# 94 of the 240 pair units by Strassen's seven products, each interleaved with a plain unit, and the elementwise work spread over a third engine

## What was changed

Rows of five or more pairs (first fields 0 to 10) now go in turns. After one or two turns of a plain unit alone, each turn is a plain unit beside a unit by Strassen's products: 47 in each block, 94 in all. A Strassen unit takes its four 128x128 weight blocks and the four 128x512 blocks of the first field, and makes seven products of three matmuls, in Winograd's form with four sums of weights (S1 to S4) and four of the field (T1 to T4). Four of the seven accumulate one after another in one PSUM bank; ScalarE copies the bank out after each of the first three, and VectorE adds the other banks to the copies and then multiplies by the second field in 512-column pieces. GpSimd now makes the weight sums and the remainders of all weights, and adds the bias of the plain units; ScalarE adds that of the Strassen units. The plain units have half the PSUM they had (two chunks), three staging buffers for six, and two weight buffers for three. The weights are laid out by blocks on the host, fields 0 and 1 share one slot, and the last unit is no longer cut into pieces. In the diff the removed lines, most helpers of SyncE, ScalarE and VectorE, and empty lines are left out.

```diff
+WARMERS = 20
 HI, LO = 0, 1
+PRODUCTS = ((HI, HI), (HI, LO), (LO, HI))
 ROWS = FIELDS - 1
+SHORTEST = 5
+T1, T2, T3, T4 = 0, 1, 2, 3
+R1, P2_BANK, P5_BANK = 0, 2, 3
 
 
 class Unit:
...
+def periods(row):
+    pairs = FIELDS - 1 - row_field(row)
+    return (pairs - 1) // 2 if pairs >= SHORTEST else 0
...
...
+        t_raw = sbuf("t_raw", [P, 2, BANK], F32)
+        t_split = sbuf("t_split", [P, 2, 4, BANK], F32R)
+        w_raw = sbuf("w_raw", [P, 2, 4, P], F32)
+        w_plain = sbuf("w_plain", [P, 2, 2, 4, P], F32R)
+        ws_raw = sbuf("ws_raw", [P, 2, 4, P], F32)
+        s_raw = sbuf("s_raw", [P, 3, P], F32)
+        c11 = sbuf("c11", [P, 2, BANK], F32)
+        c21 = sbuf("c21", [P, BANK], F32)
+        c12 = sbuf("c12", [P, 2, BANK], F32)
+        c22 = sbuf("c22", [P, 2, BANK], F32)
+        sums = ctx.enter_context(nc.psum_tensor("sums", [P, CHUNKS, COLS], F32))
+        parts = ctx.enter_context(nc.psum_tensor("parts", [P, 4, BANK], F32))
...
+            def store_plain(u, m):
+                o = CHUNKS * u.n + m
+                sp.wait_ge(biased, o + 1)
+                sp.dma_start(out_cols[:, u.pair, m, block_cols(u.blk)], staged[:, o % STAGES]
+                             ).then_inc(stored[o % STAGES], 16)
...
+            def store_late(turn):
+                store_plain(turn.plain, 1)
+                u = turn.strassen
+                if u:
+                    sp.wait_ge(s_biased, 4 * u.n + 4)
+                    sp.dma_start(out_cols[:, u.pair, 0, block_tile(u.blk, 1)], c12[:, u.n % 2]
+                                 ).then_inc(c12_stored[u.n % 2], 16)
 
             load_weights(0)
...
+            for turn in TURNS:
+                row, u, s = turn.row, turn.plain, turn.strassen
+                if u.n + 2 < len(PLAIN):
+                    load_weights(u.n + 2)
+                if turn.before:
+                    store_late(turn.before)
+                if turn is TURNS[1]:
+                    load_strassen_weights(0)
+                    load_strassen_weights(1)
+                if s and s.n + 2 < len(STRASSEN):
+                    load_strassen_weights(s.n + 2)
+                store_plain(u, 0)
+                if s:
+                    store_early(s)
...
+            def plain(turn, m, t):
+                u = turn.plain
+                if m == 0 and t == 0:
+                    pe.wait_ge(w_lo_ready, u.n + 1)
+                if t == 0 and u.n > 0:
+                    pe.wait_ge(multiplied, CHUNKS * (u.n - 1) + m + 1)
+                if turn.first and m == 0:
+                    pe.wait_ge(x_lo_ready, TILES * turn.row + t + 1)
+                for c in range(CHUNKS):
+                    for w, x in PRODUCTS:
+                        mm = pe.matmul(sums[:, m, tile(t)], w_plain[:, u.n % 2, w, PLAIN_BLOCK[m][c]],
+                                       x_split[:, turn.row % 2, x, c, tile(t)],
+                                       start=(c == 0 and w == HI and x == HI), stop=(c == CHUNKS - 1 and w == LO))
+                if t == TILES - 1:
+                    mm.then_inc(plain_done, 1)
+            def product(bank, weights, samples, opens, closes, done):
+                for w, x in PRODUCTS:
+                    mm = pe.matmul(parts[:, bank], w_strassen[:, w, weights], samples(x),
+                                   start=(opens and w == HI and x == HI), stop=(closes and w == LO),
+                                   skip_group_check=True)
+                mm.then_inc(done, 1)
...
+            def first_product(s, row):
+                pe.wait_ge(a11_lo_ready, s.n + 1)
+                if s.n >= 2:
+                    pe.wait_ge(s_multiplied, 4 * (s.n - 2) + 2)
+                product(R1 + s.n % 2, A11, x_part(row, 0, 0), True, False, chain_done)
...
+            for turn in TURNS:
+                row, s = turn.row, turn.strassen
+                coming = turn.starts()
+                if s is None:
+                    plain(turn, 0, 0)
+                    plain(turn, 0, 1)
+                    plain(turn, 1, 0)
+                    if coming:
+                        first_product(coming, row)
+                    plain(turn, 1, 1)
+                    continue
+                chain = R1 + s.n % 2
+                t_rows = TROWS.index(row)
+                plain(turn, 0, 0)
+                pe.wait_ge(s123_lo_ready, s.n + 1)
+                if turn.period == 0:
+                    pe.wait_ge(t_lo_ready, 4 * t_rows + 1)
+                pe.wait_ge(copied, 3 * s.n + 1)
+                product(chain, S2, t_part(T2), False, False, chain_done)
+                plain(turn, 1, 0)
+                if turn.period == 0:
+                    pe.wait_ge(t_lo_ready, 4 * t_rows + 2)
+                if s.n > 0:
+                    pe.wait_ge(c12_added, s.n)
+                product(P5_BANK, S1, t_part(T1), True, False, side_done)
+                if turn.period == 0:
+                    pe.wait_ge(t_lo_ready, 4 * t_rows + 3)
+                pe.wait_ge(copied, 3 * s.n + 2)
+                product(chain, S3, t_part(T3), False, False, chain_done)
+                plain(turn, 0, 1)
+                pe.wait_ge(a12_lo_ready, s.n + 1)
+                if s.n > 0:
+                    pe.wait_ge(c11_added, s.n)
+                product(P2_BANK, A12, x_part(row, 1, 0), True, True, side_done)
+                if turn.period == 0:
+                    pe.wait_ge(t_lo_ready, 4 * t_rows + 4)
+                pe.wait_ge(copied, 3 * s.n + 3)
+                product(chain, A22, t_part(T4), False, True, chain_done)
+                if coming:
+                    first_product(coming, row)
+                plain(turn, 1, 1)
+                pe.wait_ge(s4_lo_ready, s.n + 1)
+                pe.wait_ge(c22_added, s.n + 1)
+                product(P5_BANK, S4, x_part(row, 1, 1), False, True, side_done)
...
+            def round_weights(n):
+                act.wait_ge(w_landed[n % 2], 16 * (n // 2 + 1))
+                if n >= 2:
+                    act.wait_ge(plain_done, CHUNKS * (n - 1))
+                nc.scalar.copy(w_plain[:, n % 2, HI], w_raw[:, n % 2]).then_inc(w_hi_ready, 1)
...
+            def copy_p1(s):
+                act.wait_ge(chain_done, 4 * s.n + 1)
+                if s.n >= 2:
+                    act.wait_ge(c11_stored[s.n % 2], 16 * (s.n // 2))
+                nc.scalar.copy(c11[:, s.n % 2], parts[:, R1 + s.n % 2]).then_inc(copied, 1)
...
+            for turn in TURNS:
+                u, s = turn.plain, turn.strassen
+                coming = turn.starts()
+                if s is None:
+                    if u.n > 0 and u.n + 1 < len(PLAIN):
+                        round_weights(u.n + 1)
+                    if splits_next(turn):
+                        round_row(turn.row + 1, 0)
+                        round_row(turn.row + 1, 1)
+                    if turn is TURNS[PREPARE]:
+                        round_a11(0)
+                        round_s123(0)
+                    if coming:
+                        copy_p1(coming)
+                    if turn.first and periods(turn.row):
+                        round_t(turn.row, T3)
+                        round_t(turn.row, T4)
+                    if next_has_t(turn):
+                        round_t(turn.row + 1, T2)
+                        round_t(turn.row + 1, T1)
+                    continue
+                copy_u2(s)
+                if turn.period > 0:
+                    add_bias(turn.before.strassen, 4, 0, c12[:, (s.n - 1) % 2])
+                if splits_next(turn):
+                    round_row(turn.row + 1, 0)
+                if s.n + 1 < len(STRASSEN):
+                    round_a11(s.n + 1)
+                round_a12(s.n)
+                round_s4(s.n)
+                if next_has_t(turn):
+                    round_t(turn.row + 1, T2)
+                copy_u3(s)
+                if next_has_t(turn):
+                    round_t(turn.row + 1, T1)
+                if splits_next(turn):
+                    round_row(turn.row + 1, 1)
+                if s.n + 1 < len(STRASSEN):
+                    round_s123(s.n + 1)
+                if u.n + 1 < len(PLAIN):
+                    round_weights(u.n + 1)
+                if coming:
+                    copy_p1(coming)
+                add_bias(s, 1, 0, c11[:, s.n % 2])
+                add_bias(s, 2, 1, c21[:])
+                add_bias(s, 3, 1, c22[:, s.n % 2])
+                if turn.last:
+                    add_bias(s, 4, 0, c12[:, s.n % 2])
+        @block.gpsimd
+        def _(pool):
+            def low_weights(n):
+                pool.wait_ge(w_hi_ready, n + 1)
+                nc.gpsimd.tensor_tensor(w_plain[:, n % 2, LO], w_raw[:, n % 2],
+                                        w_plain[:, n % 2, HI].bitcast(F32), ALU.subtract).then_inc(w_lo_ready, 1)
+            def sum_weights(n):
+                pool.wait_ge(ws_landed[n % 2], 16 * (n // 2 + 1))
+                if n > 0:
+                    pool.wait_ge(s123_lo_ready, n)
```

(166 more changed lines are left out.)

337 lines of the change are left out of this document (205 added, 132 removed).

## The computation

```python
BATCH, NUM_FIELDS, EMBED = 2048, 16, 256        # 120 pairs
row_idx, col_idx = np.triu_indices(NUM_FIELDS, k=1)
p = emb_inputs[:, row_idx]                      # [2048, 120, 256]
q = emb_inputs[:, col_idx]
out = jnp.einsum('bpe,pef->bpf', p, weight) * q + bias
```

## Baseline

| what | before |
|---|---|
| median of the timed runs | 1333.02 us |
| profiled execution's own time | 1334.79 us |
| its span in the trace | 1333.0 us |
| mean granted TensorE clock | 0.997 of full speed |
| PE busy | 1318.4 us, 99% of the span |
| VectorE busy | 793.1 us, 59% |
| ScalarE busy | 736.4 us, 55% |
| GpSimd busy | 0.2 us, 4 instructions |
| HBM read, written | 96.59 MB, 251.66 MB |

### Profiler output for the unedited kernel

One profiled execution on the slowest core, in us unless ns is written; L12 is line 12 of the kernel. 1 busy time (PEld: TensorE's weight loads), 2 busy tenths in 40 slices (PEclk: granted clock), 3 DMA queues, 4 the chain that ended last, 5 costly groups with the idle time before them and its releaser, 6 DMA issues.

```text
span 1333.0 us, 14953 instructions
## 1 busy us (share of the span) xinstructions
PE 1318.4 (99%) x5780; PEld 1087.5 (82%) x5780; DVE 793.1 (59%) x782; ACT 736.4 (55%) x782; POOL 0.2 (0%) x4
## 2 busy tenths in 40 slices
PE   8999999999999999999999999999999999999998
PEld 6888888888888888887878888888888888888887
DVE  4666666566565656554666666665565656565554
ACT  4656655555555555554565656555555555555554
POOL 0000000000000000000000000000000000000000
PEclk8999999999999999999999999999999999999999
DMA  7888777777777776668767888777776777666665
GB/s 245 296 289 277 284 275 263 253 273 263 248 265 251 269 251 237 244 241 320 276 238 283 275 288 282 273 263 268 256 268 246 266 251 273 238 241 245 239 244 222
DMA packets 113014, 349.25 MB, mean 262 GB/s; under 512 B 12080, under 2 KB 12208, under 8 KB 112944
## 3 DMA queue, kind: packets, MB, share of 16 engines
q1 hardware_dynamic: 112944, 348.30, 74.0%
HBM read 96.59 MB, written 251.66 MB: 261 GB/s over the span
## 4 chain that ended last, share of the span: by engine, by line
PE 93%; DMA 2%; DVE 2%; ACT 2%; issue 1%; SPq 0%; DVEq 0%; ACTq 0%
PE sums L184 93%; DMA w_raw<-wt 2%; DVE staged L263 1%; ACT staged L227 1%; DVE x_split L242 1%; ACT w_split L198 0%; ACT x_split L210 0%; SPq L130 0%; SPq L143 0%; SPq L122 0%; SPq L138 0%; SPq L148 0%; DVE w_split L234 0%; DVEq L262 0%; ACTq L206 0%
## 5 line engine op out<-in xcount | busy, mean ns | idle before, releaser
L184 PE MATMUL sums<-x_split,w_split 128*128 128x512 f32 x5760 | 1311.4, 390 | 8.6 <-DVE x_split L242 6.9
L184 PEld LDWEIGHTS sums<-x_split,w_split 128*128 128x128 f32 x5760 | 1082.2, 188 | 237.7 <-issue 12.9
L227 ACT ACTIVATE staged<-staged,biases 128x1024 f32<-128x1024 f32 (+1 forms) x481 | 551.0, 1151 | 555.8 <-DVE staged L263 555.5
L263 DVE TENSOR_TENSOR staged<-sums,fields 128x1024 f32<-128x1024 f32 (+1 forms) x481 | 575.3, 1217 | 75.9 <-PE sums L184 75.3
L234 DVE TENSOR_TENSOR w_split<-w_raw,w_split 128x512 fp32r<-128x512 f32 x240 | 166.3, 693 | 448.9 <-ACT w_split L198 448.9
L198 ACT CAST w_split<-w_raw 128x512 fp32r<-128x512 f32 x240 | 145.6, 607 | 34.2 <-DMA w_raw<-wt 33.6
L242 DVE TENSOR_TENSOR x_split<-fields,x_split 128x1024 fp32r<-128x1024 f32 x60 | 70.9, 1222 | 10.5 <-ACT x_split L210 10.5
L210 ACT CAST x_split<-fields 128x1024 fp32r<-128x1024 f32 x60 | 59.9, 1045 | 2.8 <-DMA fields<-xt 2.8
L170 PE MATMUL sums<-zeros 128*128 128x512 f32 x20 | 7.1, 531 | 1.4 <-DVE zeros L246 1.4
L170 PEld LDWEIGHTS sums<-zeros 128*128 128x128 f32 x20 | 5.3, 273 | 2.8 <-DVE zeros L246 1.4
L198 ACT ACT_TABLE_LOAD x1 | 1.3, 1283 | 0.7 <-PEq L280 0.7
## 6 DMA issues: line engine op xcount, KB each, us to landing
out<-staged SPq DMA_DIRECT2D x479, 512.0 KB, 2.9
w_raw<-wt SPq DMA_DIRECT2D x240, 256.0 KB, 3.8
fields<-xt SPq DMA_DIRECT2D x31, 1024.0 KB, 6.9
fields<-xt SPq DMA_DIRECT2D x2, 512.0 KB, 5.6
out<-staged SPq DMA_DIRECT2D x2, 256.0 KB, 2.8
biases<-bt SPq DMA_DIRECT2D x1, 120.0 KB, 12.3
```

Of the source, the lines that this page charges most:

```text
L184: mm = pe.matmul(sums[:, o % SLOTS, tile(t)], w_split[:, u.n % WBUFS, w, c, P * m:P * (m + 1)], x_split[:, u.row % 2, x, c, tile(t)], star ...
L227: nc.scalar.activation(staged[:, o % STAGES, cols], staged[:, o % STAGES, cols], ACTF.Identity, bias=biases[:, column:column + 1]).then_in ...
L263: nc.vector.tensor_tensor(staged[:, o % STAGES, cols], sums[:, o % SLOTS, cols], fields[:, u.j, m, cols], ALU.mult).then_inc(multiplied, 1)
```

## Forecast, written ahead of the run

TensorE was taken to bound the kernel from end to end: 1333.0 us less 64.2 us of saved matmuls gives 1268.8 us, plus 25 us of waits makes 1294 us, between 1270 and 1338.

## Measured

Change in run time: +7.9%.

The change makes the kernel slower: 1437.92 us in the median of four runs (1437.35 to 1439.3) against 1333.17 us before, a ratio of 1.0786 with a 95% interval of 1.0767 to 1.0804. It is 104.8 us above the kernel before, where 39 us less were forecast.

What follows compares the result with a forecast made beforehand.

Steps and rivals of the forecast that it cites:

- The saving: On TensorE, 94 Strassen units need 21 matmuls where plain ones need 24: 282 fewer at 227.7 ns, 64.2 us.
- the allowance for waits: Between matmuls: 0.15 us in each of 94 turns (14 us) and 0.5 us at each of 22 rows (11 us).
- floor of 1268.8 us: Whole kernel: 1333.0 us before less the 64.2 us of saved matmuls, with no waits added.
- the 5 to 10 that I gave it: GpSimd's work per turn: about 5 us at VectorE's and ScalarE's prices, about 10 us at twice those.
- the nine instructions that I counted: VectorE per turn: two multiplies of 1217 ns and seven half-size operations, about 7 us of a 10.25 us turn.
- all half-size operations: Seven VectorE operations per turn, each put between half of 1217 ns and the 693 ns of the 512-column subtraction.
- The way to the other side that I named: GpSimd, or VectorE behind it, paces turns at 11.2 us: 94 turns lose 89 us, about 1358 us; slower given 0.15.

## Review

### Why the prediction was wrong

The change was forecast at 1294 us, faster, and took 1437.9.

**The saving was right.** 282 matmuls at 227.7 ns are 64.2 us, and the trace has exactly 282 fewer. The granted clock of TensorE was 0.990 of full speed in the mean, against 0.997 before: 43 matmuls, around waits of 2.5 to 5.7 us, fell into stretches at the lower level (1.2 GHz) and started some 427 ns apart. That cost 9 us, against 3 us before. What failed is what lay between the matmuls.

**The step that failed is the allowance for waits.** I took a turn to be safe because no engine's sum of work passes its 10.25 us of matmuls, and allowed 0.15 us of waits in each of 94 Strassen turns and 0.5 us at each of 22 row starts, 25 us in all, above a floor of 1268.8 us. Measured, the time is 169 us above that floor: the turns stand 174 us above their matmuls, 117 us of it in the Strassen turns (1.24 us each) and 57 us in the plain ones. In a Strassen turn GpSimd was busy for 9.7 us, at the upper end of the 5 to 10 that I gave it, and VectorE for 9.5, where I had about 7: the nine instructions that I counted took 8.5, and the rest is mostly work on the fields, which I left out of a turn's sum. Both sums stay under 10.25 us, and bounded nothing.

**The main cause is a loop through three engines**, from the product with weight block A12 to the same product a turn later: 11.39 us where it was read off, for 10.25 us of matmuls. VectorE adds that product to the output block C11, makes three 512-column multiplications and then that of the plain unit's second chunk; GpSimd adds the chunk's bias, makes four weight sums and a remainder, and only then the remainder of A12 that lets TensorE start the next product. 83 of the 117 us lay right before it. Two things made the loop so long, and without them the kernel took 1343.3 us: that is 94.6 of the 104.8 us by which the change lost.

**First part of it: a shared port, 56 us.** In the change, three of VectorE's 512-column multiplications in a turn had both operands in SBUF and took 1.0 to 1.2 us. With the sums of C11 and C12 written back to their PSUM banks, so that one operand comes from there, and no change of order, the multiplications of these two took 691 ns and the kernel 1381.9 us, 56.0 less. GpSimd's bias addition fell from 1381 to 1246 ns by the same edit. In the kernel before, with a stream of GpSimd subtractions added that nothing waits for, VectorE's subtractions with two SBUF inputs grew from 692 to 856 ns and from 1222 to 1952, and its multiplication with one operand in PSUM kept 1.21 us. I had priced all half-size operations by rows in which GpSimd was idle. The Trainium skill, SBUF — State Buffer, section Who interferes with whom, states that a VectorE instruction with two SBUF inputs contends with a GpSimd instruction that reads SBUF, and one with at most one SBUF input, outside the 2-port perf modes, does not; the traces agree, by the 691 and 1225 ns.

**Second part: GpSimd's order, 39 us.** Its program put four weight sums of the next unit between the last bias addition of a turn and the A12 remainder of the running unit. With the sums moved into the time in which GpSimd waited for VectorE anyway, the waits before the product with A12 fell from 83 to 16 us and the kernel took 1398.8 us, 39.1 less. With both edits it took 1343.3 us, 94.6 less, nearly the sum of the two. But they act on the same loop: of those 83 us the first edit alone took 35 off, the second alone 68, both 76, while the 25 us that the second alone lost again in the first turns of the rows came off with the first. So 56 and 39 are prices in time (55.5 and 38.6 with the other edit already in), not shares of two separate waits.

**The rest is the starts of rows and blocks.** With both causes taken out, 79 us were left above the matmuls. Moving the field sum T3 and one rounding of ScalarE, or the load of a field and the preparing of the first Strassen weights, moved the wait elsewhere: 1345.9 and 1343.8 us, and 1345.7 with both. With both, the 1 MB loads put into the second Strassen turn of a row and ScalarE's rounding of Strassen weights ahead of that of the next field, the kernel took 1317.5 us, 15.5 below before. There part of the saving of 64.2 us shows at last, with some 49 us still given back. Which of the last two moves counts most was not separated. That a late load and three staging buffers take part is shown by waits in the traces (5.3 and 3.6 us at single places; VectorE's waits for stores were 22.4 us in the 1343.3 us kernel and 5.5 us in the last), not by an edit of each alone.

**The way to the other side that I named** was GpSimd, or VectorE held up behind it, pacing the turns at 11.2 us, for 1358 us. The Strassen turns took 11.33 us in the mean, so that size was right, in part by chance (12.38 in the first of a row, 10.89 in the middle ones), but I gave it too small a chance, 0.15 for slower, and added nothing for the plain turns. Nor was it GpSimd's amount of work: the same work in another order took 39 us less; with its 403 us of bias additions moved to ScalarE, which also takes a bias out of the loop, the change still took 1373.2 us, and on the better-ordered 1343.3 us kernel the same move cost 16 us. GpSimd's price was in the bounds: a subtraction of 128x512 took 1.29 us where nothing held it up, against 693 ns on VectorE. The Trainium skill, GPSIMD Engine Reference, section Elementwise, gives a ratio of 1.96 for an addition of 2048 columns; here it is 1.29 / 0.693 = 1.86.

### What to carry to other kernels

When work is handed to idle engines, a sum of busy time per engine is not a bound on the time: write down the loop from one product to the same product a turn later, in each engine's program order, with the waits for the slowest of the earlier work, and compare its length with the turn. If GpSimd and VectorE both run, count VectorE's instructions with two SBUF inputs first, and leave one operand in PSUM where a bank can be held a little longer; it cost nothing here and gave 56 us. A wait taken out at one place of a tight schedule often returns at the next (two such sets of edits gave nothing, alone or together, and 26 us came off when two more moves joined them), so read the matmul gaps by position before and after.

### What the runs showed of the hardware

The holding-up goes both ways and lasts to the end of the instruction that came first. In the change, 91 of the 94 multiplications of C11 began while a GpSimd subtraction of 128x512 was under way; they ended 0.54 to 0.56 us after it, whether 0.17 or 0.87 us of it had been left. A GpSimd sum of 128x128 that takes 0.46 us took up to 1.45 us beside a VectorE subtraction of 128x1024, and ended 0.32 us after it; a VectorE multiplication of 0.69 us took 1.33 us when a GpSimd subtraction was under way as it began, and ended 0.54 us after that. GpSimd's bias addition over 1024 columns took 1.13 us undisturbed, about as long as ScalarE's 1.15 us, so the one-input operation was cheap and the two-input ones were not.
